# Start-up order, spread VectorE work, moved later-layer products and two tiles kept for the end in a one-core mixture-of-experts kernel

**Profile.** How to read it: one execution, slowest core, us unless ns; L and a number is a source line. 1 busy time by engine, 2 the same in 40 slices (tenths; PEclk the granted TensorE clock), 3 DMA queues, 4 the chain that set the end, 5 groups by cost and what they waited for, 6 DMA issues and landing times.

```text
span 404.3 us, 5875 instructions
## 1 busy us (share of the span) xinstructions
PE 390.2 (96%) x1729; PEld 317.2 (78%) x1730; DVE 319.5 (79%) x499; ACT 259.8 (64%) x471; POOL 84.4 (21%) x151
## 2 busy tenths in 40 slices
PE   8799899999999999999999999999999999999986
PEld 4578688888888888888778777888878888888864
DVE  3977988988988878888889888887996676656554
ACT  3765576777776675675677666567676666466534
POOL 2434122131131131131131112113112211110000
PEclk9999999999999999999999999999999999999999
DMA  5941122132132132132132122212111211100302
GB/s 131 323 157 42 39 88 82 39 93 80 41 101 68 41 105 65 41 105 66 40 105 66 39 65 69 77 39 79 39 41 52 65 42 41 41 13 14 118 0 104
DMA packets 19503, 28.83 MB, mean 71 GB/s; under 512 B 2448, under 2 KB 8976, under 8 KB 19472
## 3 DMA queue, kind: packets, MB, share of 16 engines
q1 hardware_dynamic: 18976, 27.93, 22.0%
q10 hardware_dynamic: 432, 0.53, 0.4%
q0 software_dynamic: 64, 0.00, 0.3%
HBM read 26.36 MB, written 2.10 MB: 70 GB/s over the span
## 4 chain that ended last, share of the span: by engine, by line
PE 83%; DVE 8%; DMA 3%; issue 3%; ACT 2%; POOL 1%; ACTq 0%; SPq 0%; DVEq 0%; POOLq 0%
PE acc L797 10%; PE acc L798 10%; PE acc L799 10%; PE gate L797 10%; PE gate L798 9%; PE gate L799 9%; PE up_even L797 4%; PE up_even L799 4%; PE up_even L798 4%; PE up_odd L799 4%; PE up_odd L797 4%; PE up_odd L798 4%; DMA x<-xT 2%; DVE h_low L591 1%; DMA gu_raw<-w_gate_up 1%
## 5 line engine op out<-in xcount | busy, mean ns | idle before, releaser
L326 POOL TENSOR_TENSOR gu_raw<-gu_raw 128x256 f32<-128x256 f32 x46 | 35.5, 772 | 266.4 <-DVE h_low L591 251.6
L385 ACT ACTIVATE gelu<-gate 128x512 f32<-128x512 f32 x96 | 58.4, 608 | 45.4 <-PE gate L799 44.9
L797 PE MATMUL acc<-h_high,dn_high 128*128 128x512 f32 x192 | 75.3, 392 | 5.2 <-DVE h_low L591 5.2
L797 PE MATMUL gate<-xb_high,gu_high 128*128 128x512 f32 x192 | 75.6, 394 | 1.8 <-DVE xb_low L540 0.9
L799 PE MATMUL acc<-h_low,dn_high 128*128 128x512 f32 x192 | 74.8, 390 | 0.0
L798 PE MATMUL gate<-xb_high,gu_low 128*128 128x512 f32 x192 | 74.8, 390 | 0.0
L799 PE MATMUL gate<-xb_low,gu_high 128*128 128x512 f32 x192 | 74.8, 389 | 0.0
L798 PE MATMUL acc<-h_high,dn_low 128*128 128x512 f32 x192 | 74.8, 389 | 0.0
L597 DVE TENSOR_TENSOR gate<-gate,t 128x512 f32<-128x512 f32 x46 | 32.2, 699 | 31.1 <-ACT p L421 31.1
L562 DVE TENSOR_TENSOR gu_low<-gu_raw,gu_high 128x896 fp32r<-128x896 f32 (+1 forms) x48 | 51.6, 1075 | 0.2
L797 PEld LDWEIGHTS acc<-h_high,dn_high 128*128 128x128 f32 x192 | 36.0, 188 | 14.9 <-issue 7.6
(11 more groups left out here) (134 smaller groups left out, 673.6 us busy)
## 6 DMA issues: line engine op xcount, KB each, us to landing
gu_raw<-w_gate_up SPq DMA_DIRECT2D x48, 256.0 KB, 2.8
dn_raw<-w_down SPq DMA_DIRECT2D x48, 128.0 KB, 2.0
g<-mix SPq DMA_DIRECT2D x16, 256.0 KB, 2.9
outT<-y SPq DMA_DIRECT2D x8, 256.0 KB, 2.0
x<-xT SPq DMA_DIRECT2D x2, 512.0 KB, 6.6
x<-xT ACTq DMA_DIRECT2D x2, 256.0 KB, 5.8
x<-xT SPq DMA_DIRECT2D x2, 256.0 KB, 6.1
m<-masks SPq DMA_DIRECT2D x1, 512.0 KB, 5.7
```

The lines of the kernel that those rows point to most:

```text
L326: step(pool.tensor_tensor(gu_raw[:, s, E1:E3 + 1, :], gu_raw[:, s, U1:G0 + 1, :], gu_raw[:, s, U0:U0 + 1, :].to_broadcast([P, 2, P]), ALU. ...
L385: act.activation(gelu[:, t, :], (bank_x, bank_z)[t][:], ACT.Gelu_apprx_tanh).then_inc(gelu_done[t], 1)
L797: pe.matmul(out, w_high, v_high, start=start, stop=False, skip_group_check=True)
```

**Timings so far.**

| what | value |
|---|---|
| profiled execution, and its span | 406.12 us, 404.3 us |
| TensorE busy (matmul) | 390.2 us, 96% of the span, 1729 matmuls |
| VectorE, ScalarE, GpSimd busy | 319.5, 259.8, 84.4 us |
| chain that ended last, shares | PE 83%, DVE 8%, DMA 3%, issue 3%, ACT 2% |
| granted TensorE clock | 1.00 of full in every stretch listed |
| TensorE busy in 0-10, 10-20, 20-30, 30-40 us | 8.57, 7.15, 9.67, 10.00 us |
| TensorE busy in 40-60, then 60-200 us | 18.27 of 20, then 20.00 of every 20 us |
| TensorE busy in 200-220, 220-240, 240-260, 280-300 us | 19.44, 19.73, 19.33, 19.55 of 20 us |
| TensorE busy in 385-395, 395-404 us | 7.78 of 10, 5.73 of 9 us |

**Task.**

```python
# x [2, 1024, 256], cond_8 [2, 8]
def _L0_cond_ref(x, router_logits, skill_gate, skill_up, skill_down, shared_gate, shared_up, shared_down):
    w, sel = jax.lax.top_k(softmax(router_logits), 2); w = w / w.sum(axis=-1, keepdims=True)
    # two chosen experts of 8 (weighted) and a shared one, each of inner size 1024:
    # einsum(gelu(x @ gate) * (x @ up), down)
def _L1_cond_ref(x, w, W_base, b_base, As, Bs):      # base matrix + rank-16 LoRA mixed over 8 experts
    out = jnp.einsum('btc,oc->bto', x, W_base) + b_base
    h = jnp.einsum('btc,erc->bter', x, As)
    return out + jnp.einsum('bter,eor,be->bto', h, Bs, w) * 2.0
def _L2_cond_ref(x, y, weight, mask, bias):          # and the same again as _L3
    w_bot = jnp.einsum('bg,got->bot', y, weight * mask[None, :, :])
    return jnp.einsum('bnt,bot->bno', x, w_bot) + bias
x = x + _L0(x); x = x + _L1(x); x = x + _L2(x); x = x + _L3(x)
```

**Patch.** The two small GpSimd transfers of `cond` (software DMA) go from the start of the kernel to the SyncE queue, after the other small operands. The second half of x is asked for before the logits on ScalarE's queue, and the warm-up has 9 matmuls in place of 15. The first chunk's first half becomes its own function, which runs the passes as their operands come, and the first chunks' steps on VectorE and ScalarE are put in another order. The mixing terms go by a list of chunks instead of one for each chunk from 3, the router's weights are computed in two chunks, the identity is added only on the diagonal blocks, and the four row products and x splits are spread. The later layers' products come earlier in their chunk, before two `down` products. Two of item 0's output tiles leave chunks 45 and 46 and are put around the last chunk's `down` products, in banks of their own, and the last results go to buffers that are free.

```diff
@@ -32,7 +32,7 @@
 JOBS = 1 + TOP_K
 CHUNKS = JOBS * CPE
 ALL = BATCHES * CHUNKS
-WARM_UP = 15
+WARM_UP = 9
 
 
...
@@ -51,19 +51,20 @@
 SECOND_SPLIT_AT = 27
 THIRD_SPLIT_AT = 37
 SECOND_THIRD_AT = (38, 39)
+ROW_AT = (38, 39, 40, 41)
 FOLD_AT = (40, 41)
-BIAS_SUM_AT = 30
 BIAS_AT = 42
-X1_SPLIT_AT = (42, 36)
-FINAL_AT = (43, 44, 45, 46)
+X1_SPLIT_AT = (34, 36, 42, 43)
+FINAL_AT = (44, 45)
 
 
 TERMS = 2 * GROUPS
-MIX_FROM = 3
-MASK_AT = (20, 35)
-EYE_AT = (21, 36)
-SUMS_AT = 4
-NEXT_X_FROM = 8
+MIX_AT = (*range(5, 16), 16, 16, 17, 17, 18, 18, 19, 19, 20, 20, 23, 23, 30, 30, 31, 31, 32, 32, 33, 33, 34)
+MASK_AT = (21, 35)
+EYE_AT = (22, 36)
+ROUTER_AT = (3, 4)
+SUMS_AT = 5
+NEXT_X_FROM = 9
 
 
 X1_ORDER = ((1, 0), (1, 1), (0, 0), (0, 1))
...
 
         bank_x, bank_z = bank("gate0"), bank("gate1")
         bank_y = [bank("up_even"), bank("up_odd")]
-        final_banks = bank_x, bank_z, bank_y[0], bank_y[1]
+
+        early_banks = bank_y[0], bank_x
+        final_banks = bank_z, bank_y[1], bank_y[0], bank_x
...
@@ -267,8 +273,7 @@
             load_x0(1, 0)
             load_x0(1, 1)
             for k in range(KT):
-                for t in range(HALVES):
-                    sp.wait_ge(x0_in[k][t], 16)
...
@@ -293,9 +298,12 @@
                     for dst, src in ((la, lora_a), (lb, lora_b), (base, w_base), (m, masks), (bias, biases),
                                      (b1_row, bias1.unsqueeze(0).to_broadcast([P, HID]))):
                         sp.dma_start(dst[:], src).then_inc(small_in, 16)
-                q, odd = divmod(c - MIX_FROM - 1, 2)
-                if c > WS and GS <= q < TERMS and not odd:
-                    load_g(q)
+                    for b in range(BATCHES):
+                        sp.dma_start(lora_w[:, b:b + 1], cond[b].unsqueeze(1).to_broadcast([EXPERTS, RANK])
+                                     ).then_inc(small_in, 16)
+                for q in range(GS, TERMS):
+                    if c == MIX_AT[BATCHES * (q - GS) + 1] + 4:
...
-                pool.dma_start(lora_w[:, b:b + 1], cond[b].unsqueeze(1).to_broadcast([EXPERTS, RANK])
-                               ).then_inc(lora_w_in, 16)
             step(pool.memset(eye[:], 0.0))
-            for k in range(KT):
...
-            split_x0(R3, 1, 1)
             gelu_step(0, 0)
             act.wait_ge(guh_done, 1)
             gate_up_high(1)
-            down_high(0)
             split_sum(0, 0)
             hidden_high(0, 0)
+            down_high(0)
             gelu_step(0, 1)
             split_sum(0, 1)
+            hidden_high(0, 1)
             gate_up_high(2)
             split_sum(0, 2)
-            hidden_high(0, 1)
+            gelu_step(1, 0)
             split_sum(0, 3)
-            gelu_step(1, 0)
             down_high(1)
             hidden_high(1, 0)
             gelu_step(1, 1)
@@ -513,12 +520,13 @@
                 gelu_step(c, 1)
             hidden_high(ALL - 1, 1)
             hidden_high(ALL - 1, 0)
-            for t, k in X1_ORDER:
-                x1_high(1, t, k)
-            act.wait_ge(stored, 16 * KT * HALVES)
+            for n in range(KT * HALVES):
+                if n % KT == 0:
+                    final_result(KT + n // KT, early_banks[n // KT])
+                x1_high(1, *X1_ORDER[n])
             for n in range(KT * HALVES):
                 act.wait_ge(final_mm, n + 1)
-                act.activation(y[:, n, :], final_banks[n][:], ACT.Identity, bias=bias_out[:, 1, n % KT:n % KT + 1]
+                act.activation(last_y[n], final_banks[n][:], ACT.Identity, bias=bias_out[:, 1, n % KT:n % KT + 1]
                                ).then_inc(final_out, 1)
 
         @block.vector
...
                 if c == THIRD_SPLIT_AT:
                     operand(xb_low[0][:, R3_:R3_ + BATCHES, :], mixed[:, 1],
                             xb_high[0][:, R3_:R3_ + BATCHES, :])
-                if c == BIAS_SUM_AT:
-                    dve.wait_ge(eye_added, 1)
-                    for n in range(BATCHES * KT):
+                for n, at in enumerate(ROW_AT):
+                    if c == at:
                         b, k = n // KT, n % KT
+                        dve.wait_ge(eye_added, BATCHES)
                         if n:
...
+            x_sum(0, 0)
+            hidden_step(0, 0)
+            gate_up_low(1)
+            x_sum(0, 1)
+            hidden_low(0, 0)
+            down_low(0)
+            split_sum(0, 0)
+            hidden_step(0, 1)
+            x_sum(0, 2)
+            hidden_low(0, 1)
+            split_sum(0, 1)
+            gate_up_low(2)
+            x_sum(0, 3)
+            split_sum(0, 2)
+            hidden_step(1, 0)
+            split_sum(0, 3)
             for b in range(BATCHES):
                 dve.max_index(pick[:, b, :], top[:, b, :], logits[:, b, :]).then_inc(pick_found, 1)
             dve.wait_ge(pick_found, BATCHES)
             dve.tensor_scalar(pick_safe[:], pick[:], float(EXPERTS - 1), None, ALU.min).then_inc(pick_done, 1)
-            x_sum(0, 0)
-            x_sum(0, 1)
-            hidden_step(0, 0)
-            gate_up_low(1)
-            x_sum(0, 2)
-            hidden_low(0, 0)
-            split_sum(0, 0)
-            hidden_step(0, 1)
-            down_low(0)
-            hidden_low(0, 1)
-            x_sum(0, 3)
-            split_sum(0, 1)
-            gate_up_low(2)
-            split_sum(0, 2)
-            split_sum(0, 3)
-            hidden_step(1, 0)
             down_low(1)
             hidden_low(1, 0)
             hidden_step(1, 1)
+            gate_up_low(3)
...
@@ -749,18 +760,22 @@
                     hidden_step(c - 1, 0)
                     down_low(c - 1)
                     hidden_low(c - 1, 1)
+                    if c == CHUNKS + 1:
+                        x1(0, *X1_ORDER[2])
                     hidden_low(c - 1, 0)
                 if c == CHUNKS + 1:
-                    x1(0, 0, 1)
+                    x1(0, *X1_ORDER[3])
                 recombine(c)
                 if PLAIN + 2 <= c + 2 < ALL:
                     gate_up_low(c + 2)
-                if 0 <= c - MIX_FROM < BATCHES * TERMS:
-                    mix_term(c - MIX_FROM)
-                if c == PLAIN + 1:
-                    router_weights()
+                for n in range(BATCHES * TERMS):
+                    if c == MIX_AT[n]:
+                        mix_term(n)
+                for part in range(2):
+                    if c == ROUTER_AT[part]:
+                        router_weights(part)
                 if c == CHUNKS:
-                    for t, k in X1_ORDER[:3]:
+                    for t, k in X1_ORDER[:2]:
                         x1(0, t, k)
                 for layer in range(2):
...
@@ -807,6 +822,26 @@
                 pe.wait_ge(guh_done, c + 1)
                 pe.wait_ge(gul_done, c + 1)
 
+            def first_half():
+                pe.wait_ge(guh_done, 1)
+                for n, place in enumerate((R1, R2)):
+                    pe.wait_ge(xbh_done, n + 1)
+                    for out, block in ((bank_x, (G0, G1)[n]), (bank_y[0], (U0, U1)[n])):
+                        pe.matmul(out[:], gu_high[:, 0, block, :], xb_high[0][:, place, :], start=n == 0, stop=False,
+                                  skip_group_check=True)
+                pe.wait_ge(gul_done, 1)
+                for n, place in enumerate((R1, R2)):
+                    for out, block in ((bank_x, (G0, G1)[n]), (bank_y[0], (U0, U1)[n])):
+                        pe.matmul(out[:], gu_low[:, 0, block, :], xb_high[0][:, place, :], start=False, stop=False,
+                                  skip_group_check=True)
+                for n, place in enumerate((R1, R2)):
+                    pe.wait_ge(xbl_done, n + 1)
+                    for out, block in ((bank_x, (G0, G1)[n]), (bank_y[0], (U0, U1)[n])):
+                        ins = pe.matmul(out[:], gu_high[:, 0, block, :], xb_low[0][:, place, :], start=False, stop=n == 1,
+                                        skip_group_check=True)
+                        if n == 1:
+                            ins.then_inc(gate_done[0] if out is bank_x else up0_done, 1)
...
@@ -877,6 +912,8 @@
                 ins.then_inc(aux_mm, 1)
 
             def later_layers(c):
...
@@ -899,14 +936,13 @@
             pe.wait_ge(zeros_done, 1)
             for _ in range(WARM_UP):
                 pe.matmul(bank_y[1][:], zeros[:, 0:P], zeros[:, P:], start=True, stop=True)
-            for c in range(PLAIN):
-                gate_up_ready(c)
-                plain_half(c, 0, bank_x, bank_y[c % 2], R1, R2, 1, up0_done)
-                if c:
-                    down(c - 1, 0, (0,))
-                plain_half(c, 1, bank_z, free_bank(c), X01, R3, 3, up1_done)
-                if c:
-                    down(c - 1, 1)
+            first_half()
+            plain_half(0, 1, bank_z, acc[1][1], X01, R3, 3, up1_done)
+            gate_up_ready(1)
+            plain_half(1, 0, bank_x, bank_y[1], R1, R2, 1, up0_done)
+            down(0, 0, (0,))
```

(115 more changed lines are left out.)

**Forecast.** TensorE was taken to bound the kernel, so only its idle time could be won: start 2, middle 1.3 and 1.1, end 2.1, together 6.5 us, giving 399.8 us, range 397.2 to 402.8.

**Effect.**

| | before | after |
|---|---|---|
| median of the runs (range) | 406.41 us (406.27 to 407.02), 4 runs | 395.29 us (395.16 to 395.78), 4 runs |
| profiled execution, and its span | 406.12 us, 404.3 us | 395.17 us, 393.4 us |

A forecast was written before the change was run, and what follows sets the result against it.

The forecast's parts named there:

- the size of the middle: Around 40 to 60 us 1.3 of 1.73 us idle won; from 200 to 300 us 1.1 of 1.95 us, by spreading.
- The start: Up to 20 us: x landing earlier and the reordered first chunks win about 2 us in all.
- A good microsecond earlier: At the start: how much sooner x arrives without the software transfers and with x ahead of the logits.
- The end: Around the last chunk: two tiles, 2.7 us, go into idle times of 1.80 and 0.78 us, winning 2.1 us.
- The way to a slower time: Nine chunks' later products wait for the low hidden tile, ten chunks' mixing delays VectorE: about 409 us; chance of slower 0.03.

**Why the prediction was right in its direction and wrong in its size.**

**The main cause: VectorE's extra work, spread, emptied the middle of its stalls.** With VectorE's extra work (mixing terms, router, identity, row products, x splits and sums) put back where it was, with the splits on ScalarE and the identity on GpSimd that go with it, and all else of the change kept, the kernel took 401.30 us in place of 395.29. With this spreading alone in the kernel before, it took 401.34 us in place of 406.40. So it is worth 5.1 us by itself and 6.0 us on top of the rest, about half of the 11.1 us that were won. In the trace before, TensorE lost most of the middle's 5.5 us in six places. In four of them a block of extra work stood on VectorE ahead of the hidden tile that TensorE waits for: after a mixing term and the router (3.7 us together) it lost 1.97 us. In the two others, behind the LoRA products, it waited for a gelu on ScalarE that stood behind a split held by VectorE's mixing term and product. All six were gone with the spreading alone, where 0.5 us is left in the middle. The blocks' single shares are read from these stalls; no run took one block alone.

**The step that failed is the size of the middle.** The prediction put it at 1.3 us around 40 to 60 us and 1.1 us from 200 to 300 us, 2.4 us in all. From 27 to 345 us the change won 5.45 us. The prediction had the mechanism, but took only two thirds of the 3.68 us of idle time that the table of the kernel before shows in both stretches, and gave no reason for leaving the rest, 1.3 us. It named the router, the mixing, the x sums and the row products; the stalls behind the identity with the x splits (0.69 us) and behind the LoRA products (0.80 us) it did not name, and they went as well. The trace after has no stall in the middle over 0.1 us. And idle time itself understates the stalls. In the trace a matmul is shown with 0.39 us while the next follows after 0.23 us, so each stall hides 0.16 us in the busy time of the matmul ahead, and the matmul after a stall takes 0.31 us to the next in place of 0.23. So the stall at 44.71 us, 1.73 us of idle time, cost 1.97 us with the matmul behind it; the six stalls with their 3.68 us cost 5.15 us, and small ones between 27 and 345 us 0.4 us more. The Trainium skill, "Perfetto Trace Analysis" (note under the title), says that matmul busy time is a bad metric for how close a kernel is to roofline, because matmuls are pipelined. The trace agrees that it misleads: the 3.68 us of idle time beside it are 1.5 us less than what these stalls cost.

**The start was right in its mechanism and a third too small.** It was put at 2 us; the two timelines show 2.9 us up to chunk 2. The second half of x was named as what the first chunks wait for, and the two software transfers and the logits as what holds it. Both hold: with only the software transfers put back the last of x's four blocks was split at 8.48 in place of 6.66 us and the kernel took 397.09 us, 1.8 us more than with the whole change; with only the logits put ahead of x again, the third block's split came at 7.65 in place of 6.01 us and the kernel took 396.76 us, 1.5 us more. "A good microsecond earlier" was the size that was off: all of x is there at 6.64 us, where it was at 9.27, so 2.6 us earlier. SyncE, which waits for x before it asks for the next weights, asks for them at 6.71 in place of 9.33 us. The reordered first chunks keep TensorE busy for 9.96 of 10 us between 10 and 20 us, where it was busy for 7.15, but then it waits for 0.87 and 1.00 us at 20.84 and 23.46 us. VectorE, busy for all of 10 us from 10 to 20 us and on the chain of work up to there, sets that end. What the reordering and the shorter warm-up give alone, no run shows.

**The end was right, and a little small.** Two tiles into the idle time of the last chunk were put at 2.1 us; the two timelines give about 2.4 us. With all four tiles back in chunks 43 to 46 the kernel took 397.93 us, 2.6 us more. The first tile shortens a wait of 1.80 to 0.44 us, the second fills one of 0.78 us. Here too the stalls were longer than shown, 1.96 and 0.94 us from start to start, without the slow step behind them.

**The way to a slower time did not come.** The prediction had named one: the later layers' products, moved ahead of two `down` products, would wait for the low part of the hidden tile, and two mixing terms in a chunk would make VectorE late. In the trace after, TensorE has no wait in those chunks, and none in the chunks with two terms. With the later products put back at the end of their chunks the kernel took 395.48 us, 0.2 us from the whole change: the moved place neither costs nor gives anything that these runs can tell.

Undone one by one, the parts cost 6.0 us (the spreading), 1.8 and 1.5 us (software transfers and logits, at the start), 2.6 us (the tiles) and 0.2 us (the later products), together 12.1 us where the whole gave 11.1; with the 5.1 us that the spreading gives by itself it would be 11.2. So they nearly add up. The two at the start both delay the split of x's last block, and no run undid both, so what they give together is not shown.

**What to carry to other kernels.**

Where one engine is busy for 96% of the span, the last gains are single stalls: list them from start to start of its instructions, not from idle time, and look at what stands on the engine that each waits for. In this kernel extra work was free on a second engine that was busy for up to 92% of a stretch (18.31 of 20 us from 260 to 280 us), as long as it came in small portions: one block of 3.7 us cost 1.97 us, the same work spread over more chunks less than 0.1 us. At the start, issue the transfer that all else waits for ahead of small ones, also of those on other queues: 1 KB in two software transfers cost 1.8 us here.

**What was not expected of the hardware.**

The two software transfers move 0.5 KB each, in 64 packets together. In the first 12 us of the kernel before their queue held 8.9% of 16 engines' time, by the trace's list of DMA queues (packets, MB, share):

```profile
q1 hardware_dynamic: 743, 1.23, 31.3%
q10 hardware_dynamic: 432, 0.53, 13.7%
q0 software_dynamic: 64, 0.00, 8.9%
```

That is 0.089 x 12 = 1.07 us for each of the 16 DMA engines on average, while x is under way. In the trace's list of single packets nearly all of it is 16 packets of 64 bytes, which took 0.65 to 1.21 us each; the other 48 took at most 0.03 us each. The Trainium skill, "DMA: Bandwidth & Descriptors" (SWDGE vs HWDGE vs iDMA), says that software and hardware transfers feed different queues inside each DMA engine, which takes turns among them. By that, a few tiny packets of another queue could stand between those of x. That the last block of x comes 1.8 us later when the software transfers are there, a run with them alone put back shows; the turns themselves, and how long a packet kept an engine from x, no run here does.

Ten VectorE operations of the router on 2 to 16 elements for each partition took 2.24 us (40.10 to 42.34 us), 0.22 us each, about as long as three operations on 512 elements at 0.69 us each.
